# First attention of a fused four-stage kernel: scores computed a second time, keys by queries, and value matmuls with nine moving columns

### What does this kernel compute?

```python
def _L0_xattn_ref(q, k, v, Wq, bq, Wk, bk, Wv, bv, Wo, bo):     # q = layernorm(x), k = v = ctx_1024
    qh = _split_heads(q @ Wq.T + bq)                            # 16 heads of 8
    kh = _split_heads(k @ Wk.T + bk)
    vh = _split_heads(v @ Wv.T + bv)
    scores = jnp.einsum('bhqd,bhkd->bhqk', qh, kh) * SCALE
    attn = jax.nn.softmax(scores, axis=-1)
    out = jnp.einsum('bhqk,bhkd->bhqd', attn, vh)
    out = out.transpose(0, 2, 1, 3).reshape(q.shape[0], q.shape[1], D)
    return out @ Wo.T + bo
x = x + _L0_xattn_ref(_layernorm(x, axis=-1), ctx_1024, ctx_1024, ...)
```

### Which lines change?

Projected keys and queries are split into a high and a low fp32r part, stored to a DRAM scratch as stacks of three parts per head (24 rows and 8 of zeros), and loaded back twice for each block: once dense, once with the four heads of a quad in separate columns. A score is then one fp32r matmul over 128 stacked rows. It is used for the row maxima alone. The maxima of a block are transposed; a second pair of fp32r matmuls gives the scores turned (keys on partitions, queries along the columns) with the negated maximum added by the first of the pair. One exp of 512 columns makes the turned probabilities, without sums. They are the stationary operand; eight value columns and a column of ones move, so the ninth output column is the sum of the exps, and VectorE divides a block at a time. The result is transposed once a group, and one matmul per batch applies Wo. The store that blanks `slots` moves to ScalarE's queue after the attention. The second attention keeps its code (branches for the first are dropped).

```diff
 SCALE0 = 1.0 / (D / H) ** 0.5
 SCALE1 = HD1 ** -0.5
 JOBS0 = HID0 // 128
@@ -114,10 +115,10 @@
 CONTEXT_STEPS = [13, 28, 45, 51]
-OWN_STEPS = [{"stats": 1, "power": 2, "scale": 3, "turn": 4, "copy": 5, "bias": 6},
+OWN_STEPS = [{"stats": 0, "power": 1, "scale": 2, "turn": 3, "copy": 4, "bias": 6},
              {"y_turn": 0, "y_add": 1, "stats": 4, "power": 5, "scale": 6, "turn": 7, "copy": 8, "bias": 8,
               "split": 9}]
-NEXT_STEPS = [{"stats": 9, "power": 10, "scale": 11, "turn": 12, "copy": 13, "split": 15},
+NEXT_STEPS = [{"stats": 6, "power": 7, "scale": 8, "turn": 9, "copy": 10, "split": 12},
...
+    stack = [nc.dram_tensor(f"stack{i}", [QUADS * 128, 2 * GROUP], F32, kind="Internal").ap() for i in range(2)]
...
+        class FirstAttention:
+            def __init__(self, stack):
+                s = lambda name: sem(name + "0")
+                b_ = lambda name, shape, dt=F32: sb(name + "0", shape, dt, stack)
+                self.w = {w: b_("w" + w, [128, D]) for w in "kqv"}
+                self.wo = b_("wo", [128, D])
+                self.bias = {w: b_("b" + w, [128, 1]) for w in "qk"}
+                self.bq_scaled, self.bv = b_("bq_scaled", [128, 1]), b_("bv", [128, D])
+                self.high = [b_(f"{w}_hi", [128, GROUP], F32R) for w in "kq"]
+                self.low = [b_(f"{w}_lo", [128, GROUP], F32R) for w in "kq"]
+                self.dense = {w: [b_(f"dense_{w}{i}_", [128, GROUP], F32R) for i in range(2)] for w in "kq"}
+                self.apart = {"k": [wkq_hi, wkq_lo], "q": [b_(f"apart_q{i}_", [128, BPG * 512], F32R) for i in range(2)]}
+                self.negmax = b_("negmax_b", [128, 3 * 4 * BPG])
+                self.own_head, self.own_batch = b_("own_head", [16, 4]), b_("own_batch", [16, BPG])
+                self.pick = b_("pick", [128, BPG * S], F32R)
+                self.shift = [b_(f"shift{i}_", [128, 512], F32R) for i in range(2)]
+                self.pt = [b_(f"pt{i}_", [128, 512]) for i in range(3)]
+                self.v = [b_(f"v{i}_", [128, BPG * H * VCOL]) for i in range(2)]
+                self.inverse = [b_(f"inverse{i}_", [128, 4 * BPG]) for i in range(2)]
+                self.o = [b_(f"o{i}_", [128, GROUP]) for i in range(2)]
+                self.ot = b_("ot", [128, GROUP])
+                self.kq_loaded, self.w_loaded, self.cleared = s("kq_loaded"), s("w_loaded"), s("cleared")
+                self.scaled, self.chosen = s("scaled"), s("chosen")
+                self.kq_high, self.zero_rows = s("kq_high"), s("zero_rows")
+                self.stored = [s("k_stored"), s("q_stored")]
+                self.plain_in, self.turned_in = [s("plain_a"), s("plain_b")], [s("turned_a"), s("turned_b")]
+                self.scored, self.maxed, self.turned, self.exped = s("scored"), s("maxed"), s("turned"), s("exped")
+                self.weighed, self.divided = s("weighed"), s("divided")
+                self.ahead = 6
...
+            def values_at(self, n):
+                g, u = divmod(n, UNITS)
+                return [g + 1] if u == 12 and g < NG - 1 else []
+            def outs_at(self, n, step):
+                g, u = divmod(n, UNITS)
+                return [g - 1] if u == step and 0 < g < NG else []
+            def negmax_at(self, n):
+                return (n // 4 % 3) * 4 * BPG + 4 * (n % 4)
...
+        def first_tensor(pe, A):
+            def project(g, job):
+                until(pe, bank6.read, bank6.before(("qk", 0, g, job)))
+                if job == 0:
+                    pe.wait_ge(ct_in[g], 16)
+                else:
+                    pe.wait_ge(A.scaled, 1)
+                    pe.wait_ge(bank6.read, bank6.done(("norm", 0, g)))
+                pe.matmul(bank[6][:, :], A.w["kq"[job]][:, :], (ct, xt)[job][:, group(g)],
+                          start=True, stop=True).then_inc(bank6.filled, 1)
+            def values(g):
+                until(pe, bank7.read, bank7.before(("V", 0, g)))
+                pe.wait_ge(ct_in[g], 16)
+                for b in range(BPG):
+                    ins = pe.matmul(bank[7][:, tile(b)], ct[:, tile(g * BPG + b)], A.w["v"][:, :], start=True, stop=True)
+                ins.then_inc(bank7.filled, 1)
+            def score(n):
+                block, b = divmod(n, BPG)
+                pe.wait_ge(A.plain_in[block % 2], 80 * (block // 2 + 1))
+                until(pe, A.maxed, n - 1)
+                pe.matmul(bank[n % 2][:, :], A.dense["q"][block % 2][:, tile(b)],
+                          A.apart["k"][block % 2][:, b * 512:(b + 1) * 512], start=True, stop=True).then_inc(A.scored, 1)
+            def turn_max(block):
+                pe.wait_ge(A.maxed, 4 * (block + 1))
+                until(pe, bank6.read, bank6.before(("shift", block)))
+                at = A.negmax_at(4 * block)
+                pe.transpose(bank[6][0:4 * BPG, 0:128], A.negmax[:, at:at + 4 * BPG], ident[:, :]).then_inc(bank6.filled, 1)
+            def score_turned(n):
+                block, b = divmod(n, BPG)
+                ps = bank[2 + n % 2]
+                pe.wait_ge(bank6.read, bank6.done(("shift", block)))
+                pe.wait_ge(A.turned_in[block % 2], 80 * (block // 2 + 1))
+                until(pe, A.exped, n - 1)
+                pe.matmul(ps[:, :], A.pick[:, tile(b)], A.shift[block % 2][:, :], start=True, stop=False)
+                pe.matmul(ps[:, :], A.dense["k"][block % 2][:, tile(b)],
+                          A.apart["q"][block % 2][:, b * 512:(b + 1) * 512], start=False, stop=True).then_inc(A.turned, 1)
+            def weigh(n):
+                block, b = divmod(n, BPG)
+                g, quad = divmod(block, QUADS)
+                pe.wait_ge(A.exped, n + 1)
+                if b == 0:
+                    until(pe, A.divided, block - 1)
+                    pe.wait_ge(bank7.read, bank7.done(("V", 0, g)))
+                for j in range(4):
+                    at, col = (b * H + 4 * quad + j) * VCOL, (b * 4 + j) * VCOL
+                    ins = pe.matmul(bank[4 + block % 2][:, col:col + VCOL], A.pt[n % 3][:, tile(j)],
+                                    A.v[g % 2][:, at:at + VCOL], start=True, stop=True)
+                ins.then_inc(A.weighed, 1)
+            def turn_out(g):
+                pe.wait_ge(A.divided, QUADS * (g + 1))
+                until(pe, bank7.read, bank7.before(("T", 0, g)))
+                for b in range(BPG):
+                    ins = pe.transpose(bank[7][:, tile(b)], A.o[g % 2][:, tile(b)], ident[:, :])
+                ins.then_inc(bank7.filled, 1)
+            def project_out(g):
+                pe.wait_ge(bank7.read, bank7.before(out_item(g)))
+                for b in range(BPG):
+                    ins = pe.matmul(bank[7][:, tile(b)], A.ot[:, tile(b)], A.wo[:, :], start=True, stop=True)
+                ins.then_inc(bank7.filled, 1)
+            pe.wait_ge(A.kq_loaded, 64)
+            project(0, 0)
+            norm_turn(pe, 0, 0)
+            project(0, 1)
+            pe.wait_ge(A.w_loaded, 16 * A.n_loads)
+            values(0)
+            pe.wait_ge(A.chosen, 1)
+            for n in range(A.ahead):
+                score(n)
+            turn_max(0)
+            for n in range(NU + X0.early):
+                if n + A.ahead < NU:
+                    score(n + A.ahead)
+                if n < NU:
+                    score_turned(n)
+                if n % BPG == 2 and n // BPG + 1 < NU // BPG:
+                    turn_max(n // BPG + 1)
+                if 1 <= n <= NU:
+                    weigh(n - 1)
...
+                    norm_turn(pe, *item)
+            turn_out(NG - 1)
+            project_out(NG - 1)
+        def first_scalar(act, A):
+            def high(g, job):
+                act.wait_ge(bank6.filled, bank6.upto(("qk", 0, g, job)))
+                until(act, A.stored[job], 48 * g)
+                act.activation(A.high[job][:, :], bank[6][:, :], ACT.Identity,
+                               bias=(A.bias["k"], A.bq_scaled)[job][:, :]).then_inc(A.kq_high, 1)
+            def exps(n):
+                act.wait_ge(A.turned, n + 1)
+                until(act, A.weighed, n - 2)
+                act.activation(A.pt[n % 3][:, :], bank[2 + n % 2][:, :], ACT.Exp).then_inc(A.exped, 1)
+            def copy_out(g):
+                act.wait_ge(bank7.filled, bank7.upto(("T", 0, g)))
+                if g:
+                    act.wait_ge(bank7.filled, bank7.done(out_item(g - 1)))
+                act.activation(A.ot[:, :], bank[7][:, :], ACT.Copy).then_inc(bank7.read, 1)
+            act.wait_ge(bias_scaled, 1)
+            high(0, 0)
+            norm_copy(act, 0, 0)
+            high(0, 1)
+            for n in range(NU):
+                exps(n)
+                for item in norm_at(0, n, "copy"):
+                    norm_copy(act, *item)
+                for job in A.projections(n):
+                    high(*job)
+                for g in A.outs_at(n, 3):
+                    copy_out(g)
+            copy_out(NG - 1)
+        def first_pool(p, A):
```

(211 more changed lines are left out.)

398 lines of the change are left out of this document (126 added, 272 removed).

### What does the profiler show before the change?

The page is one execution under the profiler, slowest core; times in us unless marked ns, Lnnn a source line. Parts: engine busy times, 40 slices in busy tenths (PEclk is TensorE's granted clock), DMA queues, the critical chain, the costliest instruction groups (busy, mean ns, idle before and its releaser), DMA issues.

```text
span 820.7 us, 15593 instructions
## 1 busy us (share of the span) xinstructions
PE 704.7 (86%) x4446; PEld 529.1 (64%) x4446; DVE 585.3 (71%) x1430; ACT 536.4 (65%) x1707; POOL 383.0 (47%) x356
## 2 busy tenths in 40 slices
PE   4697987888889999999998999989999986869980
PEld 2244545444767777787686767767777766769980
DVE  4769595887578888777878776687686673737664
ACT  1685664657467888988787877566577641637760
POOL 4687566663023333321502486587646242624551
PEclk9999998999999999999999999999999997979995
DMA  5000999000213222112200024033110006769935
GB/s 167 1 1 2 150 164 136 1 2 1 103 36 123 78 78 77 33 44 77 105 1 2 1 89 159 36 130 123 41 55 28 1 16 224 270 226 346 342 141 153
DMA packets 42267, 77.20 MB, mean 94 GB/s; under 512 B 5548, under 2 KB 32432, under 8 KB 37328
## 3 DMA queue, kind: packets, MB, share of 16 engines
q1 hardware_dynamic: 39696, 72.06, 29.8%
q0 software_dynamic: 2496, 4.24, 1.5%
HBM read 53.37 MB, written 23.82 MB: 94 GB/s over the span
## 4 chain that ended last, share of the span: by engine, by line
PE 58%; DVE 21%; issue 10%; DMA 4%; ACT 3%; POOL 2%; DVEq 0%; SPq 0%; POOLq 0%; ACTq 0%
PE bank L678 9%; PE bank L680 8%; PE bank L679 8%; PE bank L749 6%; PE bank L770 5%; PE bank L784 4%; DVE xn L322 3%; PE bank L1282 3%; PE bank L810 3%; PE bank L1283 3%; PE bank L1284 3%; DMA y<-slots 3%; DVE hl__x L1345 2%; DVE negmax L984 2%; ACT p L882 2%
## 5 line engine op out<-in xcount | busy, mean ns | idle before, releaser
L882 ACT ACTIVATE p<-bank,negmax 128x128 f32<-128x128 f32 x512 | 181.1, 374 | 73.0 <-DVE negmax L984 72.5
L952 POOL TENSOR_TENSOR p<-p,rtotal 128x512 f32<-128x512 f32 x128 | 134.8, 1058 | 94.7 <-DVE rtotal L991 94.6
L984 DVE TENSOR_REDUCE negmax<-bank 128x4 f32<-128x512 f32 x128 | 87.7, 686 | 81.1 <-PE bank L680 43.4
L1345 DVE TENSOR_TENSOR hl__x<-h__x,hh__x 128x512 fp32r<-128x512 f32 x144 | 116.0, 821 | 37.9 <-ACT hh__x L1334 36.2
L1332 ACT ACTIVATE h__x<-bank,b 128x512 f32<-128x512 f32 x144 | 99.1, 688 | 44.4 <-PE bank L680 24.0
L882 ACT ACTIVATION_READ_ACCUMULATOR p<-bank,negmax 128x1 f32 x512 | 109.5, 214 | 0.0
L784 PEld LDWEIGHTS bank<-ident,p 128*128 128x128 f32 x512 | 63.6, 143 | 53.4 <-issue 27.9
L1334 ACT ACTIVATE hh__x<-bank,b 128x512 fp32r<-128x512 f32 x144 | 98.0, 680 | 0.0
L784 PE MATMUL bank<-ident,p 128*128 128x128 f32 x512 | 79.7, 279 | 6.7 <-POOL p L952 5.8
L700 ACT ACTIVATE k_hi<-bank 128x512 fp32r<-128x512 f32 x64 | 38.2, 599 | 65.5 <-PE bank L680 64.0
L1206 POOL TENSOR_TENSOR w_both<-w_raw,zeros 128x512 fp32r<-128x512 f32 x18 | 26.6, 1476 | 115.9 <-PE bank L1284 100.0
(11 more groups left out here) (197 smaller groups left out, 1790.0 us busy)
## 6 DMA issues: line engine op xcount, KB each, us to landing
halves<-w_split SPq DMA_DIRECT2D x13, 1088.0 KB, 7.5
w_both<-w_split SPq DMA_DIRECT2D x10, 1088.0 KB
w_split<-w_both SPq DMA_DIRECT2D x8, 1088.0 KB, 5.0
slots<-blank SPq DMA_DIRECT2D x1, 8450.0 KB, 56.4
gate__x<-gate_rows SPq DMA_DIRECT2D x7, 1024.0 KB, 4.6
w_raw<-in_w SPq DMA_DIRECT2D x9, 512.0 KB, 4.3
y<-slots SPq DMA_DIRECT2D x23, 130.0 KB, 5.7
w_raw<-in_w SPq DMA_DIRECT2D x4, 544.0 KB, 5.9
```

Source lines behind the costliest of these rows:

```text
L882: ins = act.activation(A.p[n % SLOTS][:, j * 128:(j + 1) * 128], bank[n % 2][:, j * 128:(j + 1) * 128], ACT.Exp, bias=negmax[:, col:col + ...
L952: p.tensor_tensor(pr, pr, rtotal[:, s:s + 4].rearrange("p (h o) -> p h o", o=1).to_broadcast([128, 4, 128]), ALU.mult).then_inc(A.normed, 1)
L984: v.tensor_reduce(negmax[:, s:s + 4], bank[n % 2][:, :].rearrange("p (h s) -> p h s", h=4), AX_X, ALU.max, negate=True).then_inc(A.maxed, 1)
L1345: v.tensor_tensor(X.h_lo[r][:, :], X.h[r][:, :], X.h_hi[r][:, :].bitcast(F32), ALU.subtract).then_inc(X.lo_done, 1)
```

### How fast was the old version?

| what | value |
|---|---|
| time, median of 3 runs (lowest, highest) | 826.18 us (823.63, 826.93) |
| the profiled execution: its own time, span | 822.52 us, 820.7 us |
| mean granted TensorE clock | 0.962 |
| first and last score of the first attention (L770) start | 18.6 us, 195.1 us |
| first matmul of the experts after the attention's last one (L678) | 210.47 us |
| 40 to 180 us (49 units), busy: PE, DVE, ACT, POOL | 116.2, 109.4, 88.6, 95.2 us of 140 |
| the same at 180 to 200 us: PE, DVE | 17.7, 13.7 us of 20 |
| granted clock, stretches of 20 us from 40 us on | 1.00 1.00 0.91 0.91 0.83 1.00 1.00 1.00 |
| two scores one after the other, TensorE busy without a gap between them (L770) | start 192.76 and 194.61 us |
| the store that blanks `slots`, 8450 KB in pieces of 520 bytes | 56.4 us from issue to landing |
| 80 to 140 us, what the DMA engines moved | 133, 163, 163 GB/s |

### Did it help?

Change in run time: +5.2%.

The changed kernel took 868.9 us (median of 4 runs, 862.0 to 870.8) where the kernel before took 826.55 us (823.6 to 827.2): 1.052 times the time, 95% interval 1.048 to 1.056. It is slower by 42 us, and outside the range that was forecast. The profiled execution has a span of 867.2 us against 820.7 us.

What follows compares the result with a forecast made beforehand. TensorE was to bound the first attention at about 2.3 us a unit: 34 + 5 + 147 + 6 + 7 = 199 us against 210.5, 11 us less. With a little more off for fewer collisions, 811 us, range 788 to 836.

Steps and rivals of the forecast that it cites:

- The work of a unit at the full clock: First attention, TensorE: three fp32r matmuls at 0.23 us packed plus eight value passes at 0.11 us, about 1.65 us a unit.
- That this work is done at the full clock: First attention: TensorE bounds at about 2.3 us a unit, side work and some waits included, 147 us for 64 units.
- the 199 of the sum: First attention with its start and tail: 34 + 5 + 147 + 6 + 7 = 199 us, against 210.5 us before.
- The later start: Before the first attention: clears, stores and a load move the start to near 34 us from 18.6, first turned score 5 us later.
- The waits at group borders: First attention: each new group waits for its stores and reloads, about 2 us three times, 6 us in the sum.
- The strongest rival that was named: First attention: block loads move at only 153 GB/s, units wait for DMA at 2.7 us each, giving 836 us; no separate chance.
- The blanking store: Experts: the store now runs beside them, and the forecast gave that nothing.
- the tail: End of the first attention, after its units: takes 7 us in the sum.
- fewer collisions of VectorE and GpSimd: Whole kernel, no place named: a little more than the 11 us gain taken off, reaching 811 us.

### Why was the prediction wrong?

It forecast 811 us, 15 us faster; measured were 868.9 us, 42 us slower.

**The main cause.** The value matmuls hold 128x128 probabilities stationary and move nine value columns each. TensorE is then busy almost without a gap and yet moves few columns, and the clock that it is granted is 1.2 GHz for most of the first attention: 0.50 from 80 to 120 us. A unit (one batch and four heads; there are 64) takes 2.98 us there, where the same instructions take 1.65 us at 2.4 GHz. With 126 columns moving in place of nine, and every other instruction of TensorE kept, the clock was 0.94 as a mean, the value passes of a unit took the 0.81 us that they take with nine at the full clock, and the kernel took 827.7 us, 0.5% above the kernel before in place of 5.2%. With three more matmuls of 512 columns in each unit and the nine columns kept, the clock was 0.95 as a mean and the kernel took 862 us, no longer than without them.

**The work of a unit at the full clock: right.** Three matmuls of 0.23 us and eight passes of 0.11 us were forecast as about 1.65 us (they add up to 1.59; the 0.23 is the distance of two starts in the timeline of the kernel before). The trace has 1.65 us: 0.84 for the three matmuls and 0.81 for the passes, 0.10 each.

**That this work is done at the full clock: the step that failed.** The forecast gave 147 us to the 64 units and 6 us to their waits at the borders of groups; from the first turned score (the second computation, keys by queries) to the last value pass 195 us went by, waits included, 42 us more. That is nearly all of the 45 us by which the first matmul of the experts behind the attention came late, at 244.3 us in place of the 199 of the sum. The durations were taken from rows of the kernel before, whose clock was 0.96 as a mean. Its trace did show a clock of 0.83 to 0.91 between 80 and 140 us, where TensorE was busy for 15 to 18 of 20 us, and no rival was made of it. The Trainium skill, in TensorE: Matmul & The Clock Gate, Part 1 (The HAM clock gate), has the slower clock as the default state, released by activity; the trace agrees, with 0.50 and 1.00 as the two levels. By that rule the question of how much activity the new matmuls make should have stood in the forecast. The same page of the Trainium skill, in the section "HAM oscillation — how this bites in real kernels", puts the slow state down to gaps in which the engine waits for DMA. The trace does not agree: the fall at 128 us lies behind waits, but for VectorE and of 0.97 and 1.18 us only, and from 80 to 100 us the engine was busy for 20.00 of 20 us at 0.50.

**The later start: right for the first score, short behind it.** "Near 34 us, not 18.6" was measured as 35.3 us. The first turned score came 7.8 us later, at 43.1 us, where 5 us later was forecast; a wait of 2.0 us for the second block's load and two rounds of maxima lay between.

**The waits at group borders: about right at the clock that was assumed.** 6 us were given to three of them. At the half clock TensorE waited for loads of the stacks in one place only, for 1.4 us (at 76.9 us), probably because slow units leave the loads time; with 126 columns moving, and the clock near full, it waited for them in three places, 7.8 us in all. The strongest rival that was named, DMA at 153 GB/s pacing the units, was wrong: with the loads left out, the kernel took 872 us, no less.

**The blanking store: wrong by 10 us.** "I give that nothing"; it held back the gate rows, for which VectorE waited 8.2 us, and the experts took 233.4 us in place of 223.8. With every first score issued twice they took 233.1 us, and 223.4 us when the store was also issued during the attention. The few microseconds that were taken off for fewer collisions of VectorE and GpSimd were not seen: behind the experts 386.2 us passed in place of 384.2.

**What even a clock near full would have left.** The kernel with 126 columns reaches the experts' first matmul behind the attention at 198.0 us, where the sum of the forecast has 199: apart from the clock the sum was sound, partly by luck, as the first turned score came 4 us late and the tail took 3.7 us in place of 7. At the experts' first outward matmul, the first of their second layer, it is 11.4 us ahead of the kernel before. It then loses 12.0 us in the experts (235.8 us), where VectorE waited 10.3 us for the gate rows beside the store, and 3 us later on, whose cause stays open, and ends level: 827.7 us, where the kernel before, measured beside it, took 824.3. So at a clock near full the change would have brought nothing, mostly because of the store.

### What carries over to other kernels?

Do not judge TensorE by its busy time alone; look at the granted clock beside it, and at what its matmuls move. Here a matmul that loads 128 stationary columns to move nine took as long as one that moves 126, and a run of them was executed at half the clock, at which the other matmuls of the stretch took nearly twice their time too. Choose the operand with more columns to move, or let more useful ones ride along. And a large store put off a path goes where some small transfer may be waited for: look at what is issued in its 60 to 70 us.

### What did the runs show of the hardware that was not expected?

- One and the same instruction stream ran at either level of the clock for many units in a row: at 0.50 and 2.98 us a unit from 80 to 120 us, at 1.00 from 200 to 220 us with TensorE busy for 19.8 of the 20 us. The clock fell behind waits for VectorE (at 128 us) and also with no idle time in the 2 us before (at 70 us); it rose behind a projection with 128 moving columns (at 148 us), and behind the same projection at 86 us it did not. What tips it was not found. With each first score issued twice, one program took 841.9 to 883.9 us, the longer the lower its mean clock (0.925 to 0.886).
- Eight float32 passes over new 128x128 stationary data took 0.81 us with nine columns moving and 0.81 us with 126.
- The granted clock of a profile can be wrong ahead of its first recorded change. In the changed kernel it reads 1.00 from 36 to 66 us, but two matmuls of 512 columns start 0.42 us apart there, as in the stretches at 0.50; in the kernels with the loads left out, with four first scores and with 126 columns it reads 0.50 from 30 to 40 us. The timeline of TensorE in the changed kernel:

```profile
44.53 0.63 PE L1020 MATMUL bank<-shift,pick 128*128 128x512 f32 x1
44.95 0.63 PE L1021 MATMUL bank<-apart_q,dense_k 128*128 128x512 f32 x1
```
